# The half tile of the feed-forward layer: gate and up as one weight, high and low parts as one contraction

### What does this kernel compute?

```python
def _L0_ffn_ref(x, w_gate, s_gate, w_up, s_up, w_down, s_down):
    # w_gate, w_up: (2752, 1024) int32; w_down: (1024, 2752) int32
    xt = x.reshape(-1, orig_shape[-1])
    g = jnp.einsum('th,ih->ti', xt, w_gate.astype(x.dtype)) * s_gate
    u = jnp.einsum('th,ih->ti', xt, w_up.astype(x.dtype)) * s_up
    h = jax.nn.silu(g) * u
    out = jnp.einsum('ti,hi->th', h, w_down.astype(x.dtype)) * s_down
    return out.reshape(orig_shape)
x = x + _layernorm(_L0_attn_ref(_layernorm(x, axis=-1), ...), axis=-1)
x = x + _layernorm(_L0_ffn_ref(_layernorm(x, axis=-1), ...), axis=-1)
```

### Which lines change?

Only the half tile is touched. Its weight for gate and up is one of 128 columns, gate in the first 64 and up in the last 64, so gate comes out on partitions 0 to 63 of the bank and up on partitions 64 to 127 of the same 256 columns: 16 matmuls. What was the half for gate and the half for up (w) in the conversions and the magnitudes is now chunks 0 to 3 and chunks 4 to 7. The scale of up is applied in the split of h. The low part of h is written to partitions 64 to 127 of the tile that holds the high part, and the half tile's rows of the down weight are in memory twice, so that one matmul over 128 rows does what two over 64 rows did. In the second pass, which is not entered, the order of the last tiles changes too.

```diff
@@ -73,6 +73,13 @@
     return P if j < IF else IL
 
 
+def part_of(j, w):
+
+    if j < IF:
+        return slice(None), w, slice(None), slice(None)
+    return slice(None), 0, slice(w * KC // 2, (w + 1) * KC // 2), slice(None)
+
+
 def build(nc, x, mask_in, k_rows, q_rows, w_qk, w_v, b_qk, b_v, w_out, b_out,
           w_gu, w_gu_last, w_down, s_gu, s_gu_last, s_down, ident_in, out):
     q_rows_dram = nc.dram_tensor("q_rows_dram", [GROUPS, 2, HPG * QW], F32, kind="Internal").ap()
@@ -337,7 +344,7 @@
             def load_hidden(run, j):
 
 
-                n, rows = raw_slot(j), rows_of(j)
+                n = raw_slot(j)
                 last = before(run, j)
                 if run == 0:
                     wait(sp, gu_hi_ready, 2 * (last + 1))
@@ -347,9 +354,11 @@
                 else:
                     wait(sp, gu_done, 2 * (last + 1))
                     wait(sp, down_done, last + 1)
-                src = w_gu[j] if j < IF else w_gu_last
-                sp.dma_start(gu_raw[n][:, :, :, 0:rows], src).then_inc(gu_loaded[n], 16)
-                sp.dma_start(wd_raw[n][0:rows, :], w_down[j * P:j * P + rows, :]).then_inc(wd_loaded[n], 16)
+                if j < IF:
+                    sp.dma_start(gu_raw[n][:], w_gu[j]).then_inc(gu_loaded[n], 16)
+                else:
+                    sp.dma_start(gu_raw[n][:, 0, :, :], w_gu_last).then_inc(gu_loaded[n], 16)
+                sp.dma_start(wd_raw[n][:], w_down[j * P:(j + 1) * P, :]).then_inc(wd_loaded[n], 16)
 
             def store_out(run, t):
                 for n in range(OH):
@@ -588,15 +597,18 @@
 
             def gate_up_pass(run, j, w, k, low):
 
-                tile, rows, n = run * IT + j, rows_of(j), j % GU_RING
+                tile, n = run * IT + j, j % GU_RING
                 ws, ys = ((gu_hi[n], yt_hi), (gu_hi[n], yt_lo), (gu_lo[raw_slot(j)], yt_hi))[k]
-                dst = gu_bank[n][0:rows, w * QW:(w + 1) * QW]
+                whole = j < IF
+                dst = gu_bank[n][:, w * QW:(w + 1) * QW] if whole else gu_bank[n][:, 0:QW]
+                chunks = range(KC) if whole else range(w * KC // 2, (w + 1) * KC // 2)
                 if k == 0:
                     pe.wait_ge(gu_hi_ready, 2 * tile + w + 1)
                 if k == 2:
                     pe.wait_ge(gu_seen, 2 * tile + w + 1)
-                for c in range(KC):
-                    mm = nc.tensor.matmul(dst, ws[:, w, c, 0:rows], ys[:, c, :], start=(k == 0 and c == 0),
+                for c in chunks:
+                    mm = nc.tensor.matmul(dst, ws[:, w if whole else 0, c, :], ys[:, c, :],
+                                          start=(k == 0 and c == 0 and (whole or w == 0)),
                                           stop=(k == (2 if low else 1) and c == KC - 1))
                 return mm
 
@@ -628,11 +640,12 @@
                             wait(pe, res_added, OH * t + n + 1)
                             wait(pe, ffn_out, (run - 1) * SLOTS * OH + OH * t + n + 1)
                         hi, lo, wh = h_hi[tile % H_RING], h_lo[tile % H_RING], wd_hi[tile % WD_RING]
-                        passes = [(hi, wh), (lo, wh)] + ([(hi, wd_lo[raw_slot(j)])] if low else [])
+                        passes = [(hi[0:count], wh[0:count]), (lo[0:count], wh[0:count])] if j < IF else [(hi[:], wh[:])]
+                        passes += [(hi[0:count], wd_lo[raw_slot(j)][0:count])] if low else []
                         ends = last and j == (tiles[0] if n else tiles[-1])
                         for k, (hs, ws) in enumerate(passes):
-                            mm = nc.tensor.matmul(o_bank[t][n][:], hs[0:count, t * P:(t + 1) * P],
-                                                  ws[0:count, n * N:(n + 1) * N], start=(j == 0 and k == 0),
+                            mm = nc.tensor.matmul(o_bank[t][n][:], hs[:, t * P:(t + 1) * P],
+                                                  ws[:, n * N:(n + 1) * N], start=(j == 0 and k == 0),
                                                   stop=(ends and k == len(passes) - 1))
                     if last and (t, n) != (SLOTS - 1, OH - 1):
                         mm.then_inc(out_done, 1)
@@ -640,17 +653,18 @@
                     mm.then_inc(down_done, len(tiles))
 
             def hidden_layer(run, low):
+                late = IT - (RAW - LAG if low else LATE)
                 for j in range(IT):
                     gate_up(run, j, low)
                     if j >= LAG:
                         down(run, 0, [j - LAG], low)
-                        if j - LAG < IT - LATE:
+                        if j - LAG < late:
                             down(run, 1, [j - LAG], low)
 
                 down(run, 0, range(IT - LAG, IT - 1), low)
-                down(run, 1, range(IT - LATE, IT - LATE + 2), low)
+                down(run, 1, range(late, late + 2), low)
                 down(run, 0, [IT - 1], low, True)
-                down(run, 1, range(IT - LATE + 2, IT), low, True)
+                down(run, 1, range(late + 2, IT), low, True)
 
             transpose_y(1)
             pe.wait_ge(yt_hi_ready, 2 * SLOTS)
@@ -743,16 +757,16 @@
                     nc.scalar.activation(wo_hi[c][:], wo_raw[:, c, :], ACT.Copy).then_inc(wo_hi_ready, 1)
 
             def gu_high(run, j, w):
-                tile, rows, n = run * IT + j, rows_of(j), raw_slot(j)
+                tile, n, at = run * IT + j, raw_slot(j), part_of(j, w)
                 act.wait_ge(gu_loaded[n], 16 * loads_of(run, j))
-                wait(act, gu_done, 2 * (tile - GU_RING) + w + 1)
-                nc.scalar.activation(gu_hi[j % GU_RING][:, w, :, 0:rows], gu_raw[n][:, w, :, 0:rows], ACT.Copy).then_inc(gu_hi_ready, 1)
+                wait(act, gu_done, 2 * (tile - GU_RING) + (w if j < IF else 0) + 1)
+                nc.scalar.activation(gu_hi[j % GU_RING][at], gu_raw[n][at], ACT.Copy).then_inc(gu_hi_ready, 1)
 
             def wd_high(run, j):
-                tile, rows, n = run * IT + j, rows_of(j), raw_slot(j)
+                tile, n = run * IT + j, raw_slot(j)
                 act.wait_ge(wd_loaded[n], 16 * loads_of(run, j))
                 wait(act, down_done, tile - WD_RING + 1)
-                nc.scalar.activation(wd_hi[tile % WD_RING][0:rows, :], wd_raw[n][0:rows, :], ACT.Copy).then_inc(wd_hi_ready, 1)
+                nc.scalar.activation(wd_hi[tile % WD_RING][:], wd_raw[n][:], ACT.Copy).then_inc(wd_hi_ready, 1)
 
             def y_high(t):
                 for k in range(2):
@@ -776,7 +790,11 @@
                         gu_high(run, k + GU_RING - 1, 1)
                     act.wait_ge(h_ready, tile + 1)
                     wait(act, down_done, tile - H_RING + 1)
-                    nc.scalar.activation(h_hi[tile % H_RING][0:rows, :], h_f[tile % 2][0:rows, :], ACT.Copy).then_inc(h_hi_ready, 1)
+                    if k < IF:
+                        nc.scalar.activation(h_hi[tile % H_RING][:], h_f[tile % 2][:], ACT.Copy).then_inc(h_hi_ready, 1)
+                    else:
+                        nc.scalar.activation(h_hi[tile % H_RING][0:rows, :], h_f[tile % 2][0:rows, :], ACT.Identity,
+                                             scale=scale_gu[0:rows, k, 1:2]).then_inc(h_hi_ready, 1)
 
             def finish(run):
 
@@ -926,20 +944,19 @@
             def look(run, j, w):
 
 
-                tile, rows, n = run * IT + j, rows_of(j), raw_slot(j)
+                tile, n = run * IT + j, raw_slot(j)
                 loaded, hi_ready, seen = (gu_loaded, gu_hi_ready, gu_seen) if w < 2 else (wd_loaded, wd_hi_ready, wd_seen)
                 dve.wait_ge(loaded[n], 16 * loads_of(run, j))
-                src = gu_raw[n][:, w, :, 0:rows] if w < 2 else wd_raw[n][0:rows, :]
+                src = gu_raw[n][part_of(j, w)] if w < 2 else wd_raw[n][:]
                 if run == 0:
-                    top = w_max[:, 3 * j + w:3 * j + w + 1] if w < 2 else w_max[0:rows, 3 * j + 2:3 * j + 3]
-                    nc.vector.tensor_reduce(top, src, AX.XY if w < 2 else AX.X, ALU.max, apply_absolute_value=True).then_inc(seen, 1)
+                    nc.vector.tensor_reduce(w_max[:, 3 * j + w:3 * j + w + 1], src, AX.XY if w < 2 else AX.X, ALU.max, apply_absolute_value=True).then_inc(seen, 1)
                 elif w < 2:
                     dve.wait_ge(hi_ready, 2 * tile + w + 1)
-                    nc.vector.tensor_tensor(gu_lo[n][:, w, :, 0:rows], src, gu_hi[j % GU_RING][:, w, :, 0:rows].bitcast(F32),
+                    nc.vector.tensor_tensor(gu_lo[n][part_of(j, w)], src, gu_hi[j % GU_RING][part_of(j, w)].bitcast(F32),
                                             ALU.subtract).then_inc(seen, 1)
                 else:
                     dve.wait_ge(hi_ready, tile + 1)
-                    nc.vector.tensor_tensor(wd_lo[n][0:rows, :], src, wd_hi[tile % WD_RING][0:rows, :].bitcast(F32),
+                    nc.vector.tensor_tensor(wd_lo[n][:], src, wd_hi[tile % WD_RING][:].bitcast(F32),
                                             ALU.subtract).then_inc(seen, 1)
 
```

(24 more changed lines are left out.)

### Where does the old version spend its time?

The page is one execution under the profiler, slowest core; times in us unless marked ns, Lnnn a source line. Parts: engine busy times, 40 slices in busy tenths (PEclk is TensorE's granted clock), DMA queues, the critical chain, the costliest instruction groups (busy, mean ns, idle before and its releaser), DMA issues.

```text
span 385.2 us, 6111 instructions; the slowest of 8 cores (370.4 to 385.2 us)
## 1 busy us (share of the span) xinstructions
PE 343.3 (89%) x2132; PEld 300.8 (78%) x2132; DVE 255.8 (66%) x468; ACT 209.2 (54%) x360; POOL 131.4 (34%) x115
## 2 busy tenths in 40 slices
PE   2899999499999999888887799799999999999991
PEld 1578878388898889777666587599999999999970
DVE  4595017457566567858577758699986776788354
ACT  2432026346475566657478743767875575575311
POOL 0758647165355353467494500400000000000003
PEclk9999999789999999999898989999999999999997
DMA  6940794846345165758758040699999998620003
GB/s 197 328 139 10 220 225 148 245 142 183 118 141 174 57 165 164 183 206 274 229 150 314 2 165 0 202 304 328 334 351 343 372 352 287 257 67 2 0 3 113
DMA packets 27132, 72.16 MB, mean 187 GB/s; under 512 B 5477, under 2 KB 10741, under 8 KB 24406
## 3 DMA queue, kind: packets, MB, share of 16 engines
q1 hardware_dynamic: 27098, 71.73, 58.3%
HBM read 64.38 MB, written 7.42 MB: 186 GB/s over the span
## 4 chain that ended last, share of the span: by engine, by line
PE 67%; DMA 7%; issue 7%; ACT 7%; DVE 7%; POOL 4%; SPq 0%; DVEq 0%; ACTq 0%; POOLq 0%
PE bank L599 22%; PE bank L438 11%; PE bank L634 11%; PE bank L414 9%; PE bank L560 4%; PE bank L541 3%; DMA w_raw<-in_w_qk 3%; DVE probs L969 2%; PE bank L533 2%; POOL wv_lo L1141 2%; PE bank L483 2%; ACT pt_hi L732 2%; DMA qk_dram<-qk_parts 2%; DMA k_stack<-qk_dram 1%; ACT probs L725 1%
## 5 line engine op out<-in xcount | busy, mean ns | idle before, releaser
L991 DVE TENSOR_TENSOR pt_lo<-bank,pt_hi 128x256 fp32r<-128x256 f32 x64 | 35.6, 558 | 39.0 <-ACT pt_hi L732 37.6
L1116 POOL TENSOR_TENSOR rstd<-var_eps,neg_half 128x1 f32<-128x1 f32 x10 | 5.5, 550 | 155.2 <-DVE var_eps L859 155.2
L725 ACT ACTIVATE probs<-probs,neg_max 128x256 f32<-128x256 f32 x64 | 38.1, 613 | 28.0 <-DVE neg_max L969 25.6
L935 DVE TENSOR_REDUCE w_max<-gu_raw 128x1 f32<-128x1024 int32 (+1 forms) x44 | 52.0, 1186 | 0.0
L599 PE MATMUL bank<-yt_hi,gu_hi 128*128 128x256 f32 (+1 forms) x352 | 49.1, 283 | 0.7 <-ACT yt_hi L761 0.7
L599 PE MATMUL bank<-yt_lo,gu_hi 128*128 128x256 f32 (+1 forms) x352 | 49.1, 283 | 0.0
L749 ACT ACTIVATE gu_hi<-gu_raw 128x1024 fp32r<-128x1024 int32 (+1 forms) x44 | 45.1, 1032 | 6.3 <-PE bank L483 3.1
L599 PEld LDWEIGHTS bank<-yt_hi,gu_hi 128*128 128x128 f32 (+1 forms) x352 | 46.2, 188 | 2.5 <-ACT yt_hi L761 1.0
L599 PEld LDWEIGHTS bank<-yt_lo,gu_hi 128*128 128x128 f32 (+1 forms) x352 | 45.1, 189 | 0.0
L969 DVE CUSTOM_DVE_ANT_0 probs<-bank,mask 128x256 f32<-128x256 f32 x64 | 33.1, 551 | 17.8 <-PE bank L533 17.5
L1148 POOL TENSOR_TENSOR w_lo<-w_raw,w_hi 128x1024 fp32r<-128x1024 f32 x16 | 39.3, 2456 | 1.3
(11 more groups left out here) (96 smaller groups left out, 677.1 us busy)
## 6 DMA issues: line engine op xcount, KB each, us to landing
gu_raw<-in_w_gu SPq DMA_DIRECT2D x21, 1024.0 KB, 11.3
wd_raw<-in_w_down SPq DMA_DIRECT2D x21, 512.0 KB, 12.9
w_raw<-in_w_qk SPq DMA_DIRECT2D x16, 512.0 KB, 5.5
k_stack<-qk_dram SPq DMA_DIRECT2D x24, 256.0 KB, 4.9
wv_raw<-in_w_v SPq DMA_DIRECT2D x8, 512.0 KB, 8.5
qk_dram<-qk_parts SPq DMA_DIRECT2D x16, 256.0 KB, 2.5
wo_raw<-in_w_out SPq DMA_DIRECT2D x8, 512.0 KB, 6.4
q_stack<-qk_dram SPq DMA_DIRECT2D x24, 128.0 KB
```

Source lines behind the costliest of these rows:

```text
L725: nc.scalar.activation(pr, pr, ACT.Exp, bias=neg_max[:, m % 2, i:i + 1], scale=-1.0).then_inc(exp_done, 1)
L935: nc.vector.tensor_reduce(top, src, AX.XY if w < 2 else AX.X, ALU.max, apply_absolute_value=True).then_inc(seen, 1)
L991: nc.vector.tensor_tensor(pt_lo[n % 2][at], tr_bank[i][:, 0:WIDTH[i]].rearrange("p (j q) -> p j q", q=P), pt_hi[n % 2][at].bitcast(F32), A ...
```

### How long did it take before?

| | before |
|---|---|
| time, median of 3 runs | 389.38 us (388.25 to 390.56) |
| time of the profiled execution | 387.04 us |
| its span, slowest core (core 6) | 385.2 us |
| PE busy | 343.3 us (89%) |
| DVE busy | 255.8 us (66%) |
| ACT busy | 209.2 us (54%) |
| POOL busy | 131.4 us (34%) |
| PE, share of the chain that ended last | 67% |
| core 0: span, mean granted clock | 383.4 us, 0.975 |
| core 2 (the shortest) | 370.4 us, 0.983 |
| core 6 (the longest) | 385.2 us, 0.971 |

### What did the forecast say?

The prediction took TensorE to bound the inner layer; 1.7 us from gate and up plus 1.7 us from down made 3.4 us less, 389.38 to 386.0 us, range 384.4 to 388.0.

### Did it help?

The edit saved 1.0% of the run time.

| | before | after |
|---|---|---|
| time, median (lowest to highest) | 388.64 us (386.1 to 390.6), 20 runs | 384.9 us (382.2 to 396.0), 20 runs |
| ratio after / before | | 0.9897, 95% interval 0.9872 to 0.9921 |
| profiled execution, its span | 387.04 us, 385.2 us (core 6) | 384.93 us, 383.1 us (core 2) |
| PE busy, instructions | 343.3 us, 2132 | 343.2 us, 2112 |
| mean granted clock of the core shown | 0.971 | 0.962 |

The kernel is 1.0% faster, 4.0 us of 388.64 by the ratio (3.1 to 4.9 us). In two of the 20 runs after (395.0 and 396.0 us) some cores had a much lower granted clock, and the ratio is taken without such slow runs.

The account below looks back on a forecast made before the run.

Parts of the forecast that it names:

- TensorE bounds the layer: Inner layer: TensorE has hardly a gap, so each microsecond less of matmul at the half tile ends the kernel that much earlier.
- Gate and up: Half tile's gate and up matmuls: 16 full ones at 0.119 us replace 32 taking 3.64 us; 1.7 us saved.
- Down: Half tile's down matmuls: four become two per row block, without turns to 64 rows; 0.87 us saved twice, 1.7 us.
- No wait takes it back: Half tile's low part of h: first use 3.7 us behind the last gate and up matmul, against a 2.1 us chain.
- The larger down load and the new layout do not matter: Down weight's load: the larger load ends early enough; no size given, and the layout is not named.
- The sum: Whole kernel: 1.7 + 1.7 = 3.4 us less, from 389.38 to 386.0 us.
- The clock as the strongest way to the other side: Slowest core: a mean clock 0.01 lower would add over 4 us, giving about 391 us; no chance of its own.

### Why was the prediction right?

The main cause of the measured outcome: TensorE, which ran without a gap through the last tiles to the last matmul, had 20 matmuls fewer to issue at the last inner tile and no longer had to turn between contractions of 128 and of 64 rows. The chain of waits there became 3.58 us shorter on each of the eight cores, and the kernel 1.0% faster (388.64 to 384.9 us, 4.0 us by the ratio, interval 3.1 to 4.9). The mean span of all eight cores fell by 4.0 us too (3.4 to 4.6).

**TensorE bounds the layer, and what is saved at its last tile ends the kernel earlier.** Right. Behind the last matmul the chain is the same normalisation as before (4.1 us from its first operation on VectorE to the start of its last in both), and the granted clock was 1.00 in the stage both before and after.

**Gate and up: 16 full matmuls instead of 32 half-wide ones, 1.7 us less.** Right: 3.64 us became 1.90, 1.74 less. The narrow weight had bought almost nothing: the step from one matmul to the next was 3.64 / 32 = 0.114 us with 64 columns of weight and 0.119 us with 128. By form, in the end of the kernel before (busy us, mean ns of one), the weight loads were

```profile
L634 PEld LDWEIGHTS bank<-wd_hi,h_hi 128*128 128x128 f32 x20 | 3.8, 188 | 1.4 <-issue 0.7
...
L599 PEld LDWEIGHTS bank<-yt_lo,gu_hi 128*128 128x128 f32 x16 | 2.1, 192 | 0.0
L599 PEld LDWEIGHTS bank<-yt_hi,gu_hi 128*64 128x64 f32 x16 | 1.9, 134 | 0.1
...
L634 PEld LDWEIGHTS bank<-wd_hi,h_hi 64*128 64x128 f32 x4 | 0.7, 184 | 0.8 <-issue 0.7
```

so half the columns make a load shorter (134 against 192 ns), half the rows hardly (184 against 188 ns), and neither shortens the step of the matmul in the same measure. The Trainium skill, "TensorE: Matmul & The Clock Gate", section "LDWEIGHTS (loading the stationary operand)", says that the load's time follows the number of columns and not the contraction; the trace agrees, though half the columns took more than half the time. Its section "Back-to-back issue gap" has 131 ns from one matmul to the next for a stream of loads and matmuls with 512 columns, and N / 2.4 + 2.5 ns for an isolated one at the upper clock, as an estimate 216 ns for 512 columns and 109 for 256. The steps here were 226 to 232 ns and 119 ns: near the second, while 131 ns is not reached, and the measured steps decide.

**Down: two matmuls fewer for each of the two row blocks, and the turns gone, 1.7 us less.** Right in kind, a little small: the run of down matmuls at the end went from 10.95 us to 9.11, 1.84 less. Its parts were measured apart. With the merged matmul issued twice, so that there were 44 matmuls again, the run took 10.01 us; so the four matmuls fewer are 0.90 us. The other 10.95 - 10.01 = 0.94 us is what the 64-row form costs at equal count; the mean span of all cores was 3.1 us below before in that run (2.3 to 4.0), where gate and up alone are 1.74 us. The kernel before passes twice through a group of four matmuls with 64 rows. From the last full matmul ahead of the group to the second one behind it there are six steps, 1.79 us, against 1.36 us for the same six without a turn: 0.43 us each time, 0.86 together. The eight steps behind each group took 1.85 us against 1.81, 0.08 together. The prediction took 0.23 us for every step, which made a passage 0.41 us, and had no term for the slower steps behind it.

**No wait takes it back.** Right. The low part of h was ready 1.2 us ahead of the first weight load that reads it, and merging either part alone gave its own share: gate and up alone 387.42 us (ratio 0.9961), down alone 387.27 us (0.9958), and the whole change 384.9 us (0.9897). 0.39% and 0.42% are less than 1.03% together, but their intervals (0.07 to 0.71% and 0.20 to 0.63%) leave room for it, and the chain adds up exactly: 1.74 + 1.84 = 3.58 us.

**The larger down load and the new layout do not matter.** Right. With the layout, loads and conversions of the kernel after, but the matmuls of before, the time was 388.86 us beside 388.81 (ratio 1.0007, 0.9980 to 1.0034). The last down weight was converted at 363.72 us, and its load had been issued by 336.1 us.

**The sum: 3.4 us less, 386.0 us.** The 3.4 us were two savings of 1.74 us, each rounded down; the chain gave 3.58. The measured 384.9 us lie 1.1 us below 386.0, and 0.7 us of that are the starting value: 389.38 us was the median of three runs, and 20 runs gave 388.64. So it is the gain, 3.4 us against 4.0 (3.1 to 4.9), and the lengths in the chain that test the prediction.

**The clock as the strongest way to the other side.** The prediction took from two cores (0.975 and 0.971, 1.8 us apart) that a mean clock 0.01 lower on the slowest core adds over 4 us. Two cores do not give that rate. On the slowest profiled core the mean clock was 0.009 lower after (0.962 against 0.971), and its span was still 2.1 us shorter; and in the profiled execution before, core 7 at 0.965 took 382.3 us, core 6 at 0.971 took 385.2. Over all cores of the 32 runs of the kernel before that went into the experiments' ratios, 0.01 less goes with 3.5 us more (a fitted line), and single cores scatter by 2.2 us around it. A lower clock did not come either: the mean clock of the slowest core was 0.964 in those runs and 0.966 in the 18 of the kernel after.

What stays open: at a turn of the row count the weight load no longer starts under the matmul ahead of it, and 0.2 us, about one load, are lost; why it starts late, and why the steps behind stay longer, was not tried. The 0.4 us between the chain's 3.58 us and the 4.0 us of the ratio are inside the measurement's interval.

### What carries over to other kernels?

A half-filled tile costs nearly a full one on TensorE: with 256 columns of data a matmul over 64 weight columns took 0.114 us against 0.119. So fill the array with what would be a second matmul of the same data (gate beside up: 16 matmuls instead of 32, 1.74 us) or a second term of the same sum (high and low part stacked over 128 rows: 1.84 us with the turns). Look in the timeline for steps at which the contraction's rows change; here each passage through a 64-row group cost 0.4 us beyond its matmuls. For a gain of 1% where the cores of the profiled execution spread over 15 us, compare the length of the changed stage on every core, not the span.

### What did the hardware show that was not expected?

- Turning from a contraction over 128 rows to one over 64, or back, stretched two steps in a row from 0.23 to 0.32 to 0.34 us, 0.2 us for each turn, at all four groups looked at (two in the kernel before, two with gate and up merged alone). With four 128-row matmuls in the same place it was absent.
- At a turn the weight load started 0.32 us after the matmul ahead of it (369.49 against 369.17 us), after 0.35 us in which no load ran; between matmuls of one kind it starts with the matmul ahead.
- The steps stayed slightly longer behind a passage, 0.231 us against 0.226 in the same place without a turn.
- The last stages have the same length on all eight cores to 0.01 us, though the cores come to them up to 15 us apart.
